# A routing stage unrolled into one pipeline, layer norms moved into the attentions, and a scatter straight into the output

### What does this kernel compute?

```python
h = _L0_tok_ref(x, ...)
h = h + _L0_attn_ref(_layernorm(h), ...)
h = h + _L0_ffn_ref(_layernorm(h), ...)     # gate: gelu(x @ w1 + b1) @ w2 + b2, softmax, top 2 of 8
h = h + _L1_attn_ref(_layernorm(h), ...)
h = h + _L1_ffn_ref(_layernorm(h), ...)     # router: x @ router_w.T, softmax, top 2 of 8
...
logits = flat @ router_w.T
probs = softmax(logits)
top_w, top_i = top_k(probs, 2)
top_w = top_w / top_w.sum(-1, keepdims=True)
for e in range(E):
    w_e = sum(top_w * (top_i == e), axis=-1)[:, None]
    out = out + w_e * (gelu(flat @ w1[e] + b1[e]) @ w2[e] + b2[e])
```

### What does the change do?

- `route` and `assign` become one function, `dispatch`: one unrolled pipeline over the eight sequences on TensorE, ScalarE and VectorE, without the hardware loop and its barriers. The top two are taken from the logits, in four rounds within the pipeline; the counts are summed by matmuls on rounded operands (fp32r) into one PSUM bank, in place of two matmuls and a running sum on VectorE.
- The layer norm in front of the routing moves into the attention (`leave_*`): sequence by sequence it takes statistics on VectorE and normalises `hid` in place on GpSimd, for the last sequence on VectorE. Rows are first copied to HBM (`keep_rows`), then the normalised ones are sent to `ffn_src` (`send_rows`).
- The numbered tile marks are made by VectorE alone, with one `tensor_scalar` (compare, times token number) per tile; GpSimd's multiplication is gone. Marks are fp32r.
- The second layer's experts add straight into the output, which has 128 spare rows; the final copy is gone. The waits on weights and rows move from a separate block into the expert loop's engines; the loads of the expert weights are issued at the start of `dispatch`.
- In the second attention the transposed maxima have 8 columns instead of 128, and the entry of the sequence loads the kept rows and adds the gathered expert rows to the normalised `hid`.

In the diff, `leave_*`, `keep_rows` and `send_rows` are those of the first attention; the second has the same, with its own step numbers.

```diff
--- before.py
+++ after.py
...
+                def leave_stats(q, ts):
+                    wait_taken(dve, ("O", (q, ts.start // 2)))
+                    for t in ts:
+                        nc.vector.bn_stats(stats2[:, t, :], hid[:, q * T + t, :]).then_inc(s["stats2_done"], 1)
+
+                def leave_moments(q):
+                    if q:
+                        dve.wait_ge(s["normed2"], T * q)
+                    for t in range(T):
+                        dve.wait_ge(s["stats2_done"], q * T + t + 1)
+                        nc.vector.bn_aggr(mv2[:, t, :], stats2[:, t, :]).then_inc(s["moments2_done"], 1)
+
+                def leave_last(q):
+                    dve.wait_ge(s["rstd2_done"], 2 * q + 2)
+                    dve.wait_ge(kept, 16 * (q + 1))
+                    for t in range(T):
+                        nc.vector.tensor_scalar(hid[:, q * T + t, :], hid[:, q * T + t, :], mv2[:, t, 0:1],
+                                                rstd2[:, t:t + 1], ALU.subtract, ALU.mult).then_inc(s["normed2"], 1)
...
+                def leave_root(q):
+                    pool.wait_ge(s["moments2_done"], T * (q + 1))
+                    nc.gpsimd.tensor_scalar(rstd2[:, :], mv2[:, :, 1], LN_EPS, None, ALU.add
+                                            ).then_inc(s["rstd2_done"], 1)
...
+                def leave_norm(q, ts):
+                    pool.wait_ge(s["rstd2_done"], 2 * q + 2)
+                    pool.wait_ge(kept, 16 * (q + 1))
+                    for t in ts:
+                        nc.gpsimd.tensor_scalar(hid[:, q * T + t, :], hid[:, q * T + t, :], mv2[:, t, 0:1],
+                                                rstd2[:, t:t + 1], ALU.subtract, ALU.mult).then_inc(s["normed2"], 1)
...
+                def keep_rows(q):
+                    wait_taken(sp, ("O", (q, 0)))
+                    wait_taken(sp, ("O", (q, 1)))
+                    if q:
+                        sp.wait_ge(kept, 16 * q)
+                    sp.dma_start(acc[q * SEQ:(q + 1) * SEQ, :].rearrange("(t p) c -> p t c", p=P),
+                                 hid[:, q * T:(q + 1) * T, :]).then_inc(kept, 16)
+
+                def send_rows(q):
+                    sp.wait_ge(s["normed2"], T * (q + 1))
+                    sp.dma_start(src[q * SEQ:(q + 1) * SEQ, 0:DIM].rearrange("(t p) c -> p t c", p=P),
+                                 hid[:, q * T:(q + 1) * T, :]).then_inc(rows_sent, 16)
...
-        nmax = sb("c_nmax", [P, 2, P])
+        nmax = sb("c_nmax", [P, 2, 2 * T])
...
-def route(nc, hid, xn_all, const, w, tag, first_layer, logits):
-
-    ALL = BATCH * TILES
-    R = 8
...
-                    pool.wait_ge(s["norm_done"], R)
-                    nc.gpsimd.tensor_copy(xn_all[:, bass.ds(r * R, R), 0:DIM], xn[:, :, :]).then_inc(s["kept"], 1)
...
-def assign(nc, const, tag, first_layer, logits, xn_all, order, owner, scratch):
...
+def dispatch(nc, hid, const, w, tag, first_layer, order, owner, scratch, loads):
+
+    T, E, ALL = TILES, EXPERTS, BATCH * TILES
     G = 8
-    CHUNKS = 2 * ALL // G
+    ROUNDS = ALL // G
+    CHUNKS = 2 * ROUNDS
+    COLS = SLOT_TILES + SLOT_TILES % 2
...
+                def choose(r):
+                    part = slice(r * G, (r + 1) * G)
+                    some = [P, G, E]
+                    dve.wait_ge(s["logits_in_psum"], G // T * (r + 1))
+                    nc.vector.tensor_copy(logits[:, part, :], ps_l[:, r % 2, 0:G * E].rearrange("p (t e) -> p t e", t=G)
+                                          ).then_inc(s["logits_taken"], 1)
+                    dve.wait_ge(s["logits_taken"], r + 1)
+                    for t in range(r * G, (r + 1) * G):
+                        ins = nc.vector.max(best[:, t, :], logits[:, t, :])
+                    chain(ins)
+                    for t in range(r * G, (r + 1) * G):
+                        ins = nc.vector.max_index(where[:, t, :], best[:, t, :], logits[:, t, :])
+                    chain(ins)
+                    chain(nc.vector.tensor_copy(wheref[:, part, :], where[:, part, :]))
+                    for k in range(2):
+                        ins = nc.vector.tensor_tensor(pick[:, k, part, :], const["places"][:, 0:1, :].broadcast_to(some),
+                                                      wheref[:, part, k:k + 1].broadcast_to(some), ALU.is_equal)
+                    chain(ins)
+                    if r == 0:
+                        dve.wait_ge(s["count_begun"], 1)
+                    nc.vector.tensor_tensor(both[:, part, :], pick[:, 0, part, :], pick[:, 1, part, :], ALU.add
+                                            ).then_inc(s["marked"], 1)
+
+                nc.vector.memset(both[:, :, :].bitcast(F32), 0.0).then_inc(s["consts_in"], 1)
+                nc.vector.memset(gT[GATE_HID:GATE_HID + 1, :, :], 1.0).then_inc(s["ones_in"], 1)
+                nc.vector.memset(extra[:, :, :], 0.0)
+                for r in range(ROUNDS):
+                    choose(r)
+
+                nc.vector.tensor_tensor(e[:, :, :], best[:, :, :], best[:, :, 0:1].broadcast_to(wide),
                                         ALU.subtract).then_inc(s["shifted"], 1)
+                nc.vector.tensor_copy(extra[:, :, 0], wheref[:, :, 0])
                 dve.wait_ge(s["exp_done"], 1)
                 chain(nc.vector.tensor_reduce(norm[:, :], e[:, :, :], AX, ALU.add))
                 chain(nc.vector.reciprocal(norm[:, :], norm[:, :]))
+                chain(nc.vector.tensor_tensor(shares[:, :, :], e[:, :, 0:2],
+                                              norm[:, :].unsqueeze(2).broadcast_to([P, ALL, 2]), ALU.mult))
+                chain(nc.vector.tensor_tensor(norm[:, :], shares[:, :, 0], shares[:, :, 1], ALU.add))
                 if first_layer:
                     chain(nc.vector.tensor_scalar(norm[:, :], norm[:, :], 1e-8, None, ALU.add))
+                nc.vector.tensor_tensor(gap[:, :], shares[:, :, 0], shares[:, :, 1], ALU.subtract)
                 chain(nc.vector.reciprocal(norm[:, :], norm[:, :]))
+                nc.vector.tensor_tensor(extra[:, :, 1], shares[:, :, 1], norm[:, :], ALU.mult).then_inc(s["weighed"], 1)
+                nc.vector.tensor_tensor(extra[:, :, 2], gap[:, :], norm[:, :], ALU.mult).then_inc(s["weighed"], 1)
+
+                dve.wait_ge(s["counted"], 1)
+                rank = ps_c[:, 0:ALL * E].rearrange("p (t e) -> p t e", t=ALL)
+                count = ps_c[:, ALL * E:(ALL + 1) * E]
+                chain(nc.vector.tensor_scalar(tiles[:, :], count, 1.0 / P, (P - 1) / (2 * P), ALU.mult, ALU.add))
+                chain(nc.vector.tensor_scalar(tiles[:, :], tiles[:, :], ROUNDING, None, ALU.add))
+                chain(nc.vector.tensor_scalar(tiles[:, :], tiles[:, :], ROUNDING, None, ALU.subtract))
                 chain(nc.vector.tensor_tensor(square[:, :, :], const["lower"][:, :, :],
                                               tiles[:, :].unsqueeze(1).broadcast_to([P, E, E]), ALU.mult))
                 chain(nc.vector.tensor_reduce(first[:, :], square[:, :, :], AX, ALU.add))
+                nc.vector.tensor_tensor(last[:, :], first[:, :], tiles[:, :], ALU.add)
+                chain(nc.vector.scalar_tensor_tensor(run[:, :, :], first[:, :].unsqueeze(1).broadcast_to(wide), float(P),
+                                                     rank, ALU.mult, ALU.add))
...
                 for c in range(CHUNKS):
-                    k, g = divmod(c, ALL // G)
+                    k, g = divmod(c, ROUNDS)
                     part = slice(g * G, (g + 1) * G)
                     if c >= 2:
                         dve.wait_ge(s["numbered"], c - 1)
-                    nc.vector.tensor_tensor(
-                        tile_mark[:, c % 2, :, :], const["iota"][:, 0:SLOT_TILES].unsqueeze(1).broadcast_to([P, G, SLOT_TILES]),
-                        tilef[:, k, part].unsqueeze(2).broadcast_to([P, G, SLOT_TILES]), ALU.is_equal
-                    ).then_inc(s["tile_found"], 1)
+                    for i in range(G):
+                        at = g * G + i
+                        ins = nc.vector.tensor_scalar(numbered_mark[:, c % 2, i, :], const["iota"][:, 0:COLS],
+                                                      tilef[:, k, at:at + 1], const["token"][:, at:at + 1],
+                                                      ALU.is_equal, ALU.mult)
+                    ins.then_inc(s["tile_marked"], 1)
                     nc.vector.tensor_tensor(
                         rank_mark[:, c % 2, :, :], const["iota"][:, :].unsqueeze(1).broadcast_to([P, G, P]),
                         slotf[:, k, part].unsqueeze(2).broadcast_to([P, G, P]), ALU.is_equal
...
                                                      ALU.add, ALU.add))
                 chain(nc.vector.tensor_copy(order[:, :], number[:, :]))
...
-            @block.gpsimd
-            def _(pool):
-                for c in range(CHUNKS):
-                    g = c % (ALL // G)
-                    marks = tile_mark[:, c % 2, :, :]
```

(188 more changed lines are left out.)

393 lines of the change are left out of this document (166 added, 227 removed).

### What does the profiler show before the change?

One profiled execution on the slowest core, in us unless ns is written; L12 is line 12 of the kernel. 1 busy time (PEld: TensorE's weight loads), 2 busy tenths in 40 slices (PEclk: granted clock), 3 DMA queues, 4 the chain that ended last, 5 costly groups with the idle time before them and its releaser, 6 DMA issues. The chain is left out here.

```text
span 2276.0 us, 32655 instructions
## 1 busy us (share of the span) xinstructions
PE 1871.2 (82%) x10332; PEld 1316.5 (58%) x10332; DVE 1352.6 (59%) x3222; ACT 763.1 (34%) x1465; POOL 996.6 (44%) x744
## 2 busy tenths in 40 slices
PE   0488888896558893799999999999984479999995
PEld 0366666674346683455555655556544367777774
DVE  3455555562365764588888889887663444444442
ACT  0034444453212431354444445444430002222221
POOL 7422222210124343577576675755441044444442
PEclk9889999998657997799999999999996559999998
DMA  3122221221212221000000000000004212222222
GB/s 99 28 57 43 43 43 42 44 44 55 71 57 61 75 91 61 25 4 22 15 8 19 5 22 12 11 1 1 1 1 208 92 33 36 37 39 38 38 38 74
DMA packets 68578, 96.25 MB, mean 42 GB/s; under 512 B 12893, under 2 KB 53250, under 8 KB 67267
## 3 DMA queue, kind: packets, MB, share of 16 engines
q1 hardware_dynamic: 46004, 63.35, 9.7%
q0 software_dynamic: 21648, 30.69, 6.5%
q10 hardware_dynamic: 768, 0.20, 0.0%
HBM read 51.19 MB, written 26.87 MB: 34 GB/s over the span
## 5 line engine op out<-in xcount | busy, mean ns | idle before, releaser
L304 DVE CUSTOM_DVE_ANT_0 a_junk<-a_scores,attn0.causal_wide 128x128 f32<-128x128 f32 (+3 forms) x384 | 180.9, 488 | 192.4 <-PE a_scores L576 191.5
L912 POOL TENSOR_TENSOR c_sums<-c_sums,c_probs 128x1024 f32<-128x1024 f32 x96 | 229.5, 2391 | 118.1 <-ACT c_probs L969 115.8
L969 ACT ACTIVATE c_probs<-c_turned 128x1024 f32<-128x1024 f32 x192 | 197.0, 1026 | 226.1 <-PE c_turned L1112 226.1
L746 DVE TENSOR_REDUCE c_nmax<-c_scores 128x2 f32<-128x1024 f32 x192 | 230.4, 1200 | 68.1 <-PE c_scores L1098 66.4
L428 ACT ACTIVATE a_probs<-a_turned 128x512 f32<-128x512 f32 (+3 forms) x384 | 162.6, 441 | 209.1 <-PE a_turned L590 203.3
L1545 POOL DMA_INDIRECT ffn_acc<-ffn_y,ffn_order x71 | 112.6, 1586 | 195.5 <-ACT ffn_y L1643 189.6
L1536 POOL DMA_INDIRECT ffn_x<-ffn_src,ffn_order x142 | 137.7, 970 | 128.6 <-DVE ffn_weight L1598 85.8
L772 DVE RECIPROCAL c_den<-c_den 128x128 f32<-128x128 f32 x192 | 179.4, 939 | 13.1 <-ACT c_den L1007 12.9
L1136 PE MATMUL c_y_ps<-c_probs,c_v 128*64 128x512 f32 x768 | 183.5, 598 | 0.2 <-ACT c_y L1009 0.2
L912 POOL TENSOR_TENSOR c_sums<-c_probs 128x1024 f32<-128x1024 f32 x48 | 113.9, 2373 | 127.2 <-ACT c_probs L969 127.1
L1577 DVE COPY ffn_mxTa<-ffn_mxT_ps 128x128 f32<-128x128 f32 x142 | 41.2, 290 | 215.1 <-PE ffn_mxT_ps L1664 215.1
(11 more groups left out here) (290 smaller groups left out, 4383.0 us busy)
## 6 DMA issues: line engine op xcount, KB each, us to landing
ffn_y<-ffn_y SPq DMA_DIRECT2D x71, 96.0 KB
ffn_src<-ffn_xn_all SPq DMA_DIRECT2D x16, 392.0 KB, 5.5
a_k_stack<-a_hi SPq DMA_DIRECT2D x48, 128.0 KB, 3.1
a_q_stack<-a_hi SPq DMA_DIRECT2D x96, 64.0 KB, 2.8
ffn1.up<-in_L_up SPq DMA_DIRECT2D x1, 4608.0 KB, 27.8
a_k_stack<-a_lo SPq DMA_DIRECT2D x24, 128.0 KB, 3.1
a_q_stack<-a_lo SPq DMA_DIRECT2D x48, 64.0 KB, 2.2
c_z<-ffn_src SPq DMA_DIRECT2D x8, 384.0 KB, 3.2
```

Of the source, the lines that this page charges most:

```text
L304: nc.vector.tensor_tensor_reduce(junk[:, m % 2, 0:(q + 1) * P], rows_ps[:, m % 2, 0:(q + 1) * P], w["causal_wide"][:, (T - 1 - q) * P:T * ...
L746: nc.vector.tensor_reduce(nmax[:, u % 2, t:t + T + 1:T], rows_ps[:, :, :], AX, ALU.max).then_inc(s["max_done"], 1)
L912: nc.gpsimd.tensor_tensor(total, before, probs[:, u % 2, j, :, :], ALU.add).then_inc(s["summed"], 1)
L969: nc.scalar.activation(probs[:, u % 2, j, :, :], cols_ps[:, :, :], ACT.Exp, scale=D1 ** -0.5).then_inc(s["exp_done"], 1)
```

### What were the times without the change?

| | |
|---|---|
| time, median of 3 runs | 2278.11 us (2275.8 to 2282.51) |
| profiled execution, its own time | 2277.82 us |
| its span | 2276.0 us |
| TensorE (PE) busy | 1871.2 us, 82% |
| VectorE (DVE) busy | 1352.6 us, 59% |
| GpSimd (POOL) busy | 996.6 us, 44% |
| ScalarE (ACT) busy | 763.1 us, 34% |

### Did it help?

| | before | after |
|---|---|---|
| time, median | 2280.31 us (2275.8 to 2282.66, 4 runs) | 2163.27 us (2162.5 to 2168.55, 4 runs) |
| span of the profiled execution | 2276.0 us | 2161.2 us |

The account below looks back on a forecast made before the run. The prediction took the serial chain with barriers between attentions and experts, where no engine is full, as lying on the path to the end. Sum: 2278 - 50 - 70 - 12 + 6 = 2152 us, between 2118 and 2186.

Parts of the forecast that it names:

- The norms cost little inside the attentions: Both attentions: about 12 us VectorE and 30 us GpSimd work added in each, 6 us allowed in the sum.
- lost overlap: In the attentions, where TensorE leads: 6 us added to the forecast time for the norms and stores moved in.
- the gaps: Last attention residual to first expert transpose: 142.2 and 150.2 us to become 92 and 80, saving 50 and 70.
- The rival: Attentions: norms and stores stall in-order queues, 12% or about 150 us longer, time near 2296 us; chance of slower 0.03.
- The way to the first transpose: Ahead of the routing loop: about 19 us a layer of statistics and norms become a tail of about 6.
- The loop of the first layer: First routing loop, unrolled: 53.6 us become 38, TensorE's own work at the low clock.
- The loop of the second layer: Second routing loop, unrolled: 63.9 us with the store of old rows become 27, TensorE's work at the low clock.
- The chain of counts and slots: After each routing loop: about 10 us shorter, since most top-two work runs inside the pipeline.
- The numbering: Token numbering, 31.6 us: eight marks in 1.4 us, VectorE sets a 2.6 instead of 3.4 us step, saving 6 a layer.
- The final copy: End of the kernel: the copy's 11.9 us go whole, entered as 12 us in the sum.

### Why the prediction came out right in the whole, with steps wrong that nearly cancelled

The forecast was 2152 us (2118 to 2186) and 96% for faster; the kernel went from 2280.31 to 2163.27 us, a ratio of 0.9494 (95% interval 0.9471 to 0.9517). **The main cause is that the serial work between each attention and its experts became shorter: 142.0 to 84.2 us in the first layer and 150.2 to 102.2 us in the second, 105.7 of the 114.8 us by which the span shrank.** Over each of these gaps as a whole no engine was full (TensorE 71.5 and 73.2 us before), and every step lay on the path to the end. By steps, both layers together, each the difference of the two timelines: from the last residual to the first transpose 39.1 us, the loop 29.4, the chain of weights, counts and slots 24.4, the numbering 9.5, the way to the first expert 3.3. The final copy gave 12.1 us more.

Two of these steps hold more than their names say. In the kernel before, 8.1 and 6.1 us of the first step passed while SyncE issued weight loads in blocks of their own and no compute engine worked; the changed kernel issues them beside the loop. And 9.3 us of the second layer's loop were the store of the old rows that stood alone behind it.

The points, one by one:

- **The norms cost little inside the attentions: right.** The forecast allowed 6 us of lost overlap for about 12 us of VectorE and 30 us of GpSimd work in each attention. With norms and stores put back between attention and routing the kernel took 2204.68 us, 41 us more than the changed one: the gaps grew by 27.1 and 19.4 us and the second attention got only 4.5 us shorter, though 8.7 us of VectorE's and 37.7 of GpSimd's work left it. This is the largest single part, and it is shown by that run. The rival, that the norms would stall the attentions by 150 us, did not come; it had put them at roughly 1,240 us, where the trace of the kernel before has 492.6 us (66.7 to 559.3) and 833.8 us (877.6 to 1711.4), 1326 together.
- **The way to the first transpose: mis-sized.** The forecast replaced about 19 us of norms by a tail of 6, 13 us a layer; 22.1 and 17.0 came, as the blocks of weight loads went too. The steps that the forecast named add up to 45 and 66 us, while it entered 50 and 70 for the gaps: some 5 and 4 us had no step behind them.
- **The loop of the first layer: the size came by luck.** The forecast put it at 38 us, TensorE's own work at the low clock; it took 36.7 (before 53.6), with TensorE busy 36.4. But the granted clock was 0.95 on average, close to the high level, where the hardware loop with its barriers had 0.75. With the sequences taken one after another, all else as changed, the same loop took 80.8 us at 0.50, and TensorE was busy 64.9 of them: at the low clock 38 us was out of reach. So here the overlap pays twice, by about 16 us of filled waits and by the clock. The Trainium skill says ("TensorE: Matmul & The Clock Gate", What's actually happening) that the low rate is the default and that activity of the engine releases it, with two levels, 1.2 and 2.4 GHz; the two unrolled forms of this loop agree, 0.95 full against 0.50 with waits.
- **The loop of the second layer: wrong, the step that failed.** The forecast put the unrolled loop at 27 us, "TensorE's own work at the low clock". It took 51.3 us, and TensorE was busy 51.29 of them, its weight loads 48.73, at a granted clock of 0.53. The trace of the kernel before had already shown 43.47 us of TensorE work and 39.20 us of weight loads in that loop, at a clock of 0.59, so at such a clock no overlap could bring it to 27. Each of the 32 tiles is scored by two matmuls with 8 router columns moving and 128 tokens as weights, and at the low clock each of the two, with its loads, takes 0.52 us, as TensorE's timeline of the changed kernel shows (start us, us, line, operation):

```profile
1684.74 0.59 PE L1512 MATMUL ffn_logits_ps<-ffn1.router_a,ffn_xTa 128*128 128x8 f32 x2
...
1685.26 0.59 PE L1513 MATMUL ffn_logits_ps<-ffn1.router_b,ffn_xTb 64*128 64x8 f32 x2
```

  With the 64-column half of the router left out the loop took 34.1 us, 17 less, so TensorE alone sets it. About 7 of the 51.3 us are matmuls of the counts, which now run inside this loop. The step was forecast to save 36.9 us, store included; it saved 12.6, of which 9.3 are the store. The gap saved 47.9 us, not 70.
- **The chain of counts and slots: right, a little small.** About 10 us a layer were forecast, 12.5 and 11.9 came: the top two lie inside the loop, and the running sum on VectorE is gone. This is read from the timelines; no run took it back alone.
- **The numbering: the size was near, the reason was not.** The forecast had VectorE's marks at 2.6 us a step and 6 us a layer saved; the step is 2.95 us and 4.8 us are saved. Eight single marks take 1.91 us, not the 1.4 that was estimated. And GpSimd's multiplication, which the forecast saw behind the wait for TensorE, was not what held the old step of 3.42 us. With fp32 marks, still made by VectorE, the step was 3.41 us again; with GpSimd multiplying again but fp32r marks it was 2.76. What shortened it is that the 8 matmuls of a chunk run on fp32r marks. Before, TensorE was busy 27.58 of the 31.6 us of a numbering, without a gap once it had begun, so it was TensorE itself that VectorE waited for; now its 64 matmuls leave 15.14 us. The 128 one-hot matmuls of the kernel before are in truth 64, whose records number 128. The Trainium skill has a plain fp32 matmul make four passes through the array ("FP8 and Floating Point Precision", TensorE Precision Notes); no record here shows single passes: an fp32 matmul leaves two records where an fp32r one leaves one, and takes about twice its time, with weight loads of 27.38 against 14.25 us.
- **The final copy: right.** Forecast 11.9 us, measured 12.1, with nothing given back by the scatters into the output: from the first expert transpose of the second layer to the end it is 402.4 us, against 402.5 before to the start of the copy.

The errors nearly cancelled: the first gap gave 8 us more than forecast, the second 22 less, and the attentions lost 3 us, not 6. That is the 11 us between 2152 and 2163. So the direction and the place of the gain were foreseen; that the total came this close is in part luck.

### What carries over to other kernels?

Where stages follow each other, look for work between them that needs only a part of the stage before (here a norm per sequence) and give it to engines that have room there: putting the norms and stores back outside cost 41 us, and inside they lengthened the second attention by 4.5. Before you forecast a pipelined loop, sum the records of its fullest engine over the loop as it stands, and note the granted clock they ran at; overlap can't go below that sum, save by a higher clock, and the two loops here got different clocks (0.95 and 0.53). And before you credit the removal of a slow helper, put it back alone: here the gain was the operand type's.

### What did the runs show of the hardware that was not expected?

- The granted clock of the second layer's loop stayed low though TensorE's records leave no idle time. The stretch from 1676.40 on:

```profile
1676.40:1716.60 40.20, 40.20 (x170) 38.29 (x170) 8.70 (x88) 5.30 (x10) 0.00 (x0) 0.50 0.45 191
```

  It had been higher shortly before, as two scoring matmuls 0.32 us apart show, where those at 1684 us begin 0.52 us apart:

```profile
1670.17 0.38 PE L1513 MATMUL ffn_logits_ps<-ffn1.router_b,ffn_xTb 64*128 64x8 f32 x2
1670.49 0.39 PE L1512 MATMUL ffn_logits_ps<-ffn1.router_a,ffn_xTa 128*128 128x8 f32 x2
```

  At that rate, with transposes 0.11 us apart as at 1672 us, the eight sequences would take about 27 us (an estimate: 8 times 8 transposes of 0.11 and 8 scoring matmuls of 0.32 us, without the counts). So the 27 us of the forecast, meant for the low clock, are what the work takes at the high one. Before the clock fell the engine ran groups of 128-column transposes and of 8-column matmuls behind full weight loads. In the runs with GpSimd multiplying again and with fp32 marks, whose edits lie behind this loop, it ran at 0.50 throughout and took 53.8 us. Why the clock fell was not tried and stays open. The Trainium skill ("TensorE: Matmul & The Clock Gate", What's actually happening) lets the clock follow the engine's recent activity; the two unrolled forms of the first layer's loop agree with that (0.95 with records in 36.4 of 36.7 us, 0.50 in 64.9 of 80.8). Yet in this stretch the records are busy and the clock is low all the same, and the hardware loop of the first layer, with records in 41.6 of 53.6 us, had 0.75, so these rows do not tell what set it here.
- With GpSimd multiplying again, VectorE's compare of 576 columns with two inputs takes 1.35 us; the first one of a numbering, with GpSimd idle, takes 0.76. The Trainium skill names such a contention ("GPSIMD Engine Reference", the table's SBUF interfaces: VectorE instructions with two SBUF inputs), and this compare agrees. It began while GpSimd was multiplying and ended 0.6 us after GpSimd's instruction (620.35 against 619.73 us), as if it had waited for it. The 1024-column compare, also with two inputs, began just before GpSimd's next multiplication and took 1.21 us, as in the changed kernel (1.22).
- A `tensor_scalar` of 72 columns with two per-partition scalars takes about 0.23 us (eight in 1.82 us, start to start), so eight narrow marks cost 2.5 times the wide compare of 0.76 us.
